# An attention and feed-forward block on 8 cores: leaving out the identity products between the first ten units of row scores

## The chip, the cores and the metric

One Trainium2 chip, 8 cores; each core computes one of the 8 sequences of the batch, and no core waits for another. The metric is the device time in microseconds of the slowest core. The engines are TensorE (PE in the rows, PEld its weight loads), VectorE (DVE), ScalarE (ACT), GpSimd (POOL) and SyncE (SP, here the issuer of the transfers).

## The reference, cut to what matters

```python
h = state_space_kernel(...)                # (8, 192, 512), from x
h = concatenate([h, txt], axis=1)          # 192 + 128 = 320 tokens of 512
h = h + attention(layernorm(h), Wq, Wk, Wv, Wo, bo)
h = h + ffn(layernorm(h), w_gate, w_up, w_down)   # ternary weights, 8-bit rows

# attention: 32 heads of 16, 8 key/value heads, 4 query heads share one
scores  = einsum('bhqd,bhkd->bhqk', q, k) / 4
weights = softmax(scores)
attn    = einsum('bhqk,bhkd->bhqd', weights, v)
```

## The kernel before

A core goes through three stages: the state-space kernel (to about 50 us of the profile), the attention (to about 150 us) and the feed-forward part. Every engine has its own program, written out in order, and semaphores join them. The order of the work around the change is the order in which each engine's program is written.

The softmax needs each query's largest score ahead of the exponentials. So the scores are made twice. First come the *rows*: `rows(r)` makes the scores of 256 (head, token) pairs against all 320 tokens, two matrix products (L467) into two banks of the accumulator memory, and `maximum(r)` on VectorE (L1248) reduces both to two columns of `maxima`. There are 40 such units r (4 pairs of key/value heads, 10 units each). Units use the banks in turns of two, so `rows(r)` waits (`s_mr >= r - 1`) until the maximum of unit r - 2 is done. After each five units TensorE turns ten columns of maxima (`transpose_maxima(g)`, L483), VectorE makes two parts of the negated shift of them (`shifts(g)`, L1255 and L1257, semaphore `s_nm`), and two transfers that SyncE issues bring them into the query operand.

Then come the scores again, with the keys on the partitions and the shift added: `scores(n, h)` (L496, L500), whose exponentials ScalarE takes (L864), and `weighted` (L518, L521), which multiplies the weights with the values. Scores of unit n run `LAG = 10` units behind the rows: in turn r of the loop stand `scores(r - 10, 0)`, the transposition if it is due, `rows(r)`, `scores(r - 10, 1)`.

In the first ten turns there are no scores yet. In turns 7, 8 and 9 (`VALUES_AT = 7`) stand the projections of the values (`project_values`, L445, four products of 128x128 in f32 each), which wait once for `s_nm >= 2`, the end of `shifts(0)`. They end with the semaphore `s_vp`; ScalarE waits for it ahead of its copy of the values (L839), loads the table of its exponential behind that copy, and takes the first exponential. In the other turns from 1 on, `keep_clock(bank[0], 2)` makes two products of the identity with itself (L376), whose result nobody reads: bank 0 is written anew by `scores`.

The first unit of rows waits for the query operands, which transfers assemble (`stack`, L330); the second one waits in addition for ScalarE's and VectorE's first pass over the last projection (`s_q1`, `s_r1`).

Of the kernel before, what the change touches and what calls it, by code (L numbers as in the profile page):

```python
# [44 lines left out]
GU = 5  # L45
# [73 lines left out]
def program(nc, I, out):  # L119
    ctx = ExitStack()  # L120
    with ctx:
# [103 lines left out]
        bank = [ps[:, k, :] for k in range(8)]  # L225
# [70 lines left out]
        with nc.Block() as block:  # L296
# [67 lines left out]
            def _(pe):  # L364
# [8 lines left out]
                def keep_clock(to, n):  # L373

                    for _ in range(n):
                        mm(to[:, 0:128], ident, ident, start=True, stop=True)  # L376
# [66 lines left out]
                def project_values(i):  # L443
                    for c in range(FC):
                        ins = mm(bank[VBANK][:, 128 * i:128 * i + 128], xT[:, c, 128 * i:128 * i + 128], wv[:, c, :], start=(c == 0), stop=(c == FC - 1))  # L445
                    return ins
# [5 lines left out]
                def rows(r):  # L452

                    p, unit = divmod(r, UNITS)
                    if unit == 0:
                        if p == 0:
                            pe.wait_ge(s_qp, 16 * len(QUERY_BY_POOL))
                        pe.wait_ge(s_qs[p], 16 * (TERMS if p else TERMS - len(QUERY_BY_POOL)))
                    if r == 1:

                        pe.wait_ge(s_q1, 5)
                        pe.wait_ge(s_r1, 5)
                    if r >= 2:
                        pe.wait_ge(s_mr, r - 1)
                    for k in range(2):
                        t = 2 * unit + k
                        ins = mm(bank[R0 + 2 * (r % 2) + k][:, 0:SEQ], qsf[p][0:KR, 128 * t:128 * t + 128], ks[0:KR, 2 * p + t // 10, :], start=True, stop=True)  # L467
                    ins.then_inc(s_m, 1)

                def transpose_maxima(g):  # L470
                    pe.wait_ge(s_mr, GU * (g + 1))
                    if g == 2:

                        pe.wait_ge(s_v, 1)
                    if g >= 3 and g % 2 == 1:

                        pe.wait_ge(s_oe, g - 2)
                    if g >= 4 and g % 2 == 0:

                        pe.wait_ge(s_an, NORMS * (g // 2 - 1))  # L480
                    if g == SCALE_DOWN - 1:
                        total(2, 3, bank[7 - g % 2][:, SEQ:])
                    tr(MT[g], mx[:, GT * g:GT * g + GT], ident).then_inc(s_mt, 1)  # L483

                def scores(n, h):

                    g, u = divmod(n, GU)
                    if n == 0 and h == 0:
                        pe.wait_ge(s_pad, 1)
                    if u == 0 and h == 0:  # L490
                        pe.wait_ge(s_sh[g], 32)
                    if n >= 1:
                        pe.wait_ge(s_e, 2 * n + h - 1)
                    o = bank[h][:, 0:SEQ]
                    if u < 4:
                        ins = mm(o, ks[0:KR + 2, g, 128 * (u // 2):128 * (u // 2) + 128], qs[g // 2][0:KR + 2, GRP * (g % 2) + 2 * (u % 2) + h, :], start=True, stop=True)  # L496
                    else:

                        for half in range(2):
                            ins = mm(o[64 * half:64 * half + 64], ks[0:KR + 2, g, HEAD:SEQ], qs[g // 2][0:KR + 2, GRP * (g % 2) + 2 * h + half, :], start=True, stop=True)  # L500
                    ins.then_inc(s_sc, 1)

                def weighted(p, gp, ch):

                    g = 2 * p + gp
                    if ch == 0 and not p:
                        pe.wait_ge(s_v, 1)
                    if ch == 0 and p:

                        pe.wait_ge(s_an, NORMS * p)  # L510
                    if ch == 0:

                        pe.wait_ge(s_nm, 2 * min(2 * p + 2 + gp, KVH))
                    pe.wait_ge(s_e, 2 * (UNITS * p + GU * gp + (2, 4, 5)[ch]))
                    for j in range(GRP):
                        o = bank[OA0 + gp][32 * j:32 * j + 32, 0:SEQ]
                        if ch < 2:
                            ins = mm(o, vt[:, ch, g, :], pr[p % 2][:, 2 * gp + ch, j, :], start=(ch == 0), stop=False)  # L518
                        else:
                            half = slice(64 * (j % 2), 64 * (j % 2) + 64)  # L520
                            ins = mm(o, vt[half, 2, g, :], pr[p % 2][half, 4, 2 * gp + j // 2, :], start=False, stop=True)  # L521
                    if ch == 2:
                        ins.then_inc(s_av, 1)

                def by_token(p):

                    pe.wait_ge(s_oe, 2 * p + 2)
                    pe.wait_ge(s_nm, 2 * min(2 * p + 4, KVH))
                    for i, t0 in enumerate(OUT_TOKENS):
                        half, k = (1, i - 1) if i else (0, 0)  # L530
                        for gp in range(2):
                            at = 256 * k + 128 * gp
                            ins = tr(bank[OA0 + half][:, at:at + 128], os_[p % 2][:, gp, t0:t0 + 128], ident)
                        if i != 1:
                            ins.then_inc(s_pv, 1)

                def turn_outputs(p):

                    for i, t0 in enumerate(OUT_TOKENS):
                        half = min(i, 1)  # L540
                        pe.wait_ge(s_no, 2 * p + half + 1)
                        ins = tr(bank[OA0 + half][:, t0:t0 + 128], no[p % 2][:, i, :], ident)
                        if i != 1:
                            ins.then_inc(s_to, 1)

                def project_out(t, pair):
                    a = aT[:, pair, TOK[t][0]:TOK[t][0] + 128] if t < 2 else aT2[:, pair, :]
                    return mm(bank[OUTB[t]], a, wo[:, pair, :], start=(pair == 0), stop=(pair == PAIRS - 1))  # L548

                def residual(t):  # L550

                    pe.wait_ge(s_rb, 3)
                    mm(bank[OUTB[t]], ident, (H0[:, 0, :], TX[:])[t], start=False, stop=False)
# [3 lines left out]
                for r in range(ALL + LAG + BY_TOKEN + TURN_OUT + 1):  # L557
                    n = r - LAG
                    if 0 <= n < ALL:
                        scores(n, 0)  # L560
                    if r > GU and r % GU == 1 and r < ALL + GU:
                        transpose_maxima(r // GU - 1)
                    if r < ALL:
                        rows(r)
                    if 0 <= n < ALL:
                        scores(n, 1)
                    if VALUES_AT <= r < VALUES_AT + 3:
                        if r == VALUES_AT:

                            pe.wait_ge(s_nm, 2)  # L570
                        ins = project_values(r - VALUES_AT)
                        if r == VALUES_AT + 2:
                            ins.then_inc(s_vp, 1)
                    elif 1 <= r < 2 * GU:
                        keep_clock(bank[0], 2)
                    for w in at.get(n, ()):
                        weighted(*w)
                    if n >= UNITS and n % UNITS == BY_TOKEN:
                        by_token(n // UNITS - 1)
                    if n >= UNITS and n % UNITS == BY_TOKEN + TURN_OUT:  # L580
                        turn_outputs(n // UNITS - 1)
                    for unit, t, pair in PROJECT_UNITS:
                        if n == unit:

                            pe.wait_ge(s_mr, ALL)
                            pe.wait_ge(s_wo, 16)
                            pe.wait_ge(s_an, NORMS * pair + NORMS)
                            project_out(t, pair)
                    if n == RESIDUAL_UNIT:
                        residual(0)  # L590
# [921 lines left out]
```

## Time and profile before

| | us |
|---|---|
| median of 3 runs (195.60, 195.61, 198.28) | 195.61 |
| the profiled execution's own time | 194.62 |
| its span (slowest core, core 3) | 192.7 |
| spans of the eight cores | 188.3 to 192.7 |
| TensorE busy (core 3) | 135.9 |
| VectorE busy | 128.5 |
| ScalarE busy | 122.5 |

Busy times are sums over an execution of stages with different limits. The profiled execution's time is 1.9 us over its span; what is worked out on the span is carried to the time with that distance. A granted clock of 1.00 is TensorE's 2.4 GHz, 0.50 is 1.2 GHz; a figure between the two in a stretch means that the clock changed within it.

### The profile page before, as it was taken

The numbers are of one execution on the slowest core, as the hardware profiler recorded it, in microseconds if no ns is written. First come the engines' busy times: TensorE is split into PE (matmuls) and PEld (weight loads), VectorE is DVE, ScalarE is ACT, GpSimd is POOL, SyncE is SP. The second block draws the span as 40 slices with busy tenths as digits, with TensorE's granted clock in tenths as the row PEclk, the third lists the DMA queues.
The fourth block names the chain that finished last, engine by engine and source line by source line (L and its number), as shares of the span: only waits on it lengthen the run. The fifth ranks groups of instructions, "written<-read, shape, count | busy, mean of one in ns | idle before, by whom it ended". The sixth has DMA issues, their size and how long they took to land.

```text
span 192.7 us, 3530 instructions; the slowest of 8 cores (188.3 to 192.7 us)
## 1 busy us (share of the span) xinstructions
PE 135.9 (71%) x1366; PEld 80.5 (42%) x1366; DVE 128.5 (67%) x267; ACT 122.5 (64%) x237; POOL 60.4 (31%) x72
## 2 busy tenths in 40 slices
PE   0004004646899930698899899899999999899970
PEld 0003003546899920487333433434434344345440
DVE  2999999967361430576886877965683848887740
ACT  4999999995534570594876757666554047678500
POOL 2002299995961400297069000000000322211000
PEclk9999999965559997579999999999999999999997
DMA  6899999940199999701200100000000000000030
GB/s 155 250 330 332 322 358 349 321 145 3 43 299 291 265 101 175 112 2 41 67 1 0 32 3 2 1 4 1 0 3 0 0 0 0 0 3 0 0 112 28
DMA packets 7794, 20.00 MB, mean 104 GB/s; under 512 B 1186, under 2 KB 4834, under 8 KB 5986
## 3 DMA queue, kind: packets, MB, share of 16 engines
q1 hardware_dynamic: 7586, 19.45, 36.0%
q0 software_dynamic: 192, 0.33, 1.6%
q8 instruction: 11, 0.18, 0.4%
q14 instruction: 5, 0.04, 0.1%
HBM read 16.49 MB, written 0.66 MB: 89 GB/s over the span
## 4 chain that ended last, share of the span: by engine, by line
PE 57%; ACT 15%; issue 7%; DMA 7%; DVE 6%; POOL 4%; POOLq 0%; DVEq 0%; ACTq 0%
PE banks L496 6%; PE banks L467 6%; PE banks L548 6%; PE banks L518 6%; PE banks L397 5%; DMA work<-work 5%; PE banks L413 4%; PE banks L521 3%; PE banks L632 3%; PE banks L653 3%; ACT work L719 3%; PE banks L376 2%; PE banks L500 2%; PE banks L636 2%; POOL work L981 2%
## 5 line engine op out<-in xcount | busy, mean ns | idle before, releaser
L1248 DVE TENSOR_REDUCE maxima<-banks 128x2 f32<-128x640 f32 x40 | 32.5, 817 | 8.8 <-PE banks L467 8.5
L467 PE MATMUL banks<-work 96*128 96x320 bf16 x80 | 19.0, 320 | 9.9 <-DMA work<-work 9.5
L864 ACT ACTIVATE raw_weights<-banks 128x320 f32<-128x320 f32 x40 | 16.0, 438 | 10.4 <-PE banks L496 7.1
L864 ACT ACTIVATE work<-banks 128x320 f32<-128x320 f32 x40 | 16.5, 438 | 7.1 <-PE banks L496 4.2
L376 PE MATMUL banks<-constants 128*128 128x128 f32 x44 | 9.0, 350 | 15.6 <-DVE moments L1113 15.6
L496 PE MATMUL banks<-work 98*128 98x320 bf16 x64 | 18.4, 304 | 2.0 <-DMA work<-attention_weights 0.8
L1027 POOL TENSOR_SCALAR row_scalars<-row_scalars 128x1 f32<-128x1 f32 x3 | 0.7, 230 | 50.3 <-DVE row_scalars L1319 50.3
L397 PE MATMUL banks<-work 128*32 128x16 f32 x528 | 10.6, 214 | 8.2 <-issue 6.5
L284 DVE TENSOR_TENSOR work<-work,banks 128x768 f32<-128x768 f32 x16 | 14.1, 942 | 2.2 <-PE banks L397 2.2
L748 ACT ACTIVATE quantised_weights<-raw_weights 128x2048 bf16<-128x2048 f32 x8 | 15.2, 1908 | 0.0
L376 PEld LDWEIGHTS banks<-constants 128*128 128x128 f32 x44 | 8.3, 262 | 16.2 <-issue 15.6
L632 PE MATMUL banks<-quantised_weights,raw_weights 128*128 128x512 bf16 x64 | 14.6, 379 | 0.6 <-DVE work L1366 0.5
L397 PEld LDWEIGHTS banks<-work 128*32 128x32 f32 x528 | 10.1, 156 | 8.9 <-issue 6.9
L413 PE MATMUL banks<-quantised_weights,attention_weights 128*128 128x128 f32 (+1 forms) x80 | 13.2, 334 | 0.0
L496 PEld LDWEIGHTS banks<-work 98*128 98x128 bf16 x64 | 5.9, 96 | 17.1 <-ACT work L864 6.8
L413 PEld LDWEIGHTS banks<-quantised_weights,attention_weights 128*128 128x128 f32 x80 | 12.9, 224 | 0.1
L467 PEld LDWEIGHTS banks<-work 96*128 96x128 bf16 x80 | 7.4, 102 | 12.7 <-DMA work<-work 9.7
L1234 DVE SCALAR_TENSOR_TENSOR work<-banks,work 128x320 f32<-128x320 f32 x5 | 2.5, 490 | 14.8 <-ACT work L812 14.8
L548 PE MATMUL banks<-attention_weights,raw_weights 128*128 128x512 f32 x24 | 12.0, 609 | 0.0
L874 ACT ACTIVATE raw_weights<-banks,row_scalars 128x512 f32<-128x512 f32 x10 | 6.8, 682 | 5.5 <-PE banks L632 4.6
L1022 POOL TENSOR_SCALAR quantised_weights<-raw_weights,inverse_weight_scales 128x2048 int16<-128x2048 f32 x4 | 7.8, 1971 | 7.6 <-DVE inverse_weight_scales L1169 7.6
L1011 POOL TENSOR_SCALAR quantised_weights<-raw_weights,inverse_weight_scales 128x2048 int16<-128x2048 f32 x3 | 5.9, 1974 | 13.4 <-DVE work L1238 13.4
(228 smaller groups left out, 310.6 us busy)
## 6 DMA issues: line engine op xcount, KB each, us to landing
raw_weights<-w_gate SPq DMA_DIRECT2D x4, 1024.0 KB, 12.8
raw_weights<-w_up SPq DMA_DIRECT2D x4, 1024.0 KB, 24.7
raw_weights<-w_down SPq DMA_DIRECT2D x4, 1024.0 KB, 9.9
work<-work SPq DMA_DIRECT2D x26, 80.0 KB, 6.3
attention_weights<-wq SPq DMA_DIRECT2D x1, 1024.0 KB, 18.6
attention_weights<-wo SPq DMA_DIRECT2D x1, 1024.0 KB, 30.1
out<-raw_weights SPq DMA_DIRECT2D x2, 256.0 KB
quantised_weights<-params SPq DMA_DIRECT2D x1, 384.0 KB, 4.4
```

What stands on the lines that cost most here:

```text
L284: return tt(SF[k % RING][u].rearrange("p g (j a q) -> p (g j) a q", j=HJ, a=NP), (cosq, sinq)[u][:, c, :].unsqueeze(2).to_broadcast(shape) ...
L376: mm(to[:, 0:128], ident, ident, start=True, stop=True)
L397: ins = mm(KP[NA * j:NA * j + NA, CH * k + i, :], SF[k % RING][u][:, i, NA * j:NA * j + NA], T[:, HJ * (CH * k + i) + j, :], start=(u == 0 ...
L413: ins = mm(bank[PROJ[n]][:, tokens], w, xT[:, c, tokens], start=(c == 0), stop=(c == FC - 1))
L467: ins = mm(bank[R0 + 2 * (r % 2) + k][:, 0:SEQ], qsf[p][0:KR, 128 * t:128 * t + 128], ks[0:KR, 2 * p + t // 10, :], start=True, stop=True)
L496: ins = mm(o, ks[0:KR + 2, g, 128 * (u // 2):128 * (u // 2) + 128], qs[g // 2][0:KR + 2, GRP * (g % 2) + 2 * (u % 2) + h, :], start=True, ...
L518: ins = mm(o, vt[:, ch, g, :], pr[p % 2][:, 2 * gp + ch, j, :], start=(ch == 0), stop=False)
L548: return mm(bank[OUTB[t]], a, wo[:, pair, :], start=(pair == 0), stop=(pair == PAIRS - 1))
L632: ins = mm(bank[b[n % 2]], xqT[t % 2][:, c, :], w[:, c, 512 * n:512 * n + 512], start=(c == 0), stop=(c == FC - 1))
L748: A(junk, raw_slot[slot], ACT.Abs, accum_out=acc[:, m, r:r + 1]).then_inc(s_abs, 1)
L864: A(dst, bank[h][:, 0:SEQ], ACT.Exp).then_inc(s_e, 1)
L1248: v.reduce_max(mx[:, 2 * r:2 * r + 2], ps[:, k:k + 2, 0:SEQ], axis=AX.X).then_inc(s_mr, 1)
```

## The change

The branch of the loop that called `keep_clock` in the turns 1 to 6 is gone. Nothing takes its place: the products of rows, the transposition and the projections of the values stand in the same order as before. The three other calls of `keep_clock`, ahead of the loop, stay.

```diff
@@ -571,8 +571,6 @@
                         ins = project_values(r - VALUES_AT)
                         if r == VALUES_AT + 2:
                             ins.then_inc(s_vp, 1)
-                    elif 1 <= r < 2 * GU:
-                        keep_clock(bank[0], 2)
                     for w in at.get(n, ()):
                         weighted(*w)
```

TensorE's program from the first rows to the last projection of values, before and after: L467 are the rows (two products a unit), L376 the identity products, L483 the transposition of the maxima, L445 the projections of the values.

```order
 L376 MATMUL banks<-constants 128x128 x4
+L467 MATMUL banks<-work 128x320 x12
+L483 MATMUL banks<-constants,maxima 10x128
 L467 MATMUL banks<-work 128x320 x4
-L376 MATMUL banks<-constants 128x128 x2
-L467 MATMUL banks<-work 128x320 x2
-L376 MATMUL banks<-constants 128x128 x2
-L467 MATMUL banks<-work 128x320 x2
-L376 MATMUL banks<-constants 128x128 x2
-L467 MATMUL banks<-work 128x320 x2
-L376 MATMUL banks<-constants 128x128 x2
```

What was six pairs of identity products between units 1 to 7 is now none; units 0 to 5 stand next to each other up to the transposition, and units 6 and 7 behind it.

## Rows read from the trace of the kernel before

**Rows 1.** Spans and mean granted clock of four of the eight cores.
```profile
core 0: 188.8 us, clock 0.922
core 1: 191.2 us, clock 0.969
core 3: 192.7 us, clock 0.923
core 6: 190.6 us, clock 0.959
```

**Rows 2.** The chain that ended last, core 3: start, duration in us, what.
```profile
79.69 0.69 PE banks L467 x2
80.39 0.85 PE banks L376 x4
...
84.55 0.56 PE banks L376 x4
85.11 0.27 PE banks L467 x2
85.38 0.45 PE banks L376 x4
...
86.93 1.02 PE banks L445 x8
...
89.39 0.91 PE banks L445 x8
...
90.32 0.48 ACT work L839
...
90.82 1.28 ACT L864
92.11 0.45 ACT work L864
```

**Rows 3.** TensorE of core 3 in order of time: start, duration, what, idle before.
```profile
81.03 0.74 PE L467 MATMUL banks<-work 96*128 96x320 bf16 x2
81.57 1.06 PE L376 MATMUL banks<-constants 128*128 128x128 f32 x4
...
91.10 0.30 PE L496 MATMUL banks<-work 98*128 98x320 bf16 x1 [0.81 <-DMA work<-attention_weights]
```

**Rows 4.** VectorE of core 3 in order of time, same columns.
```profile
80.60 0.82 DVE L1248 TENSOR_REDUCE maxima<-banks 128x2 f32<-128x640 f32 x1
81.81 0.82 DVE L1248 TENSOR_REDUCE maxima<-banks 128x2 f32<-128x640 f32 x1 [0.40 <-PE banks L467]
83.20 0.82 DVE L1248 TENSOR_REDUCE maxima<-banks 128x2 f32<-128x640 f32 x1 [0.56 <-PE banks L467]
...
86.16 0.27 DVE L1255 TENSOR_SCALAR attention_weights<-banks 10x128 bf16<-10x128 f32 x1
86.46 0.28 DVE L1257 SCALAR_TENSOR_TENSOR attention_weights<-banks,attention_weights 10x128 bf16<-10x128 f32 x1
```

**Rows 5.** Core 3 by stretch: length, busy by engine, then granted clock, DMA share, GB/s.
```profile
79.00:80.00 1.00, 0.57 (x3) 0.22 (x3) 0.94 (x2) 0.44 (x3) 0.00 (x0) 0.50 0.83 146
...
84.00:85.00 1.00, 1.00 (x8) 0.91 (x6) 0.44 (x2) 1.00 (x5) 1.00 (x2) 0.67 0.00 0
```

**Rows 6.** Core 1: second unit of rows on TensorE, a stretch, and the copy of values.
```profile
77.65 0.69 PE L467 MATMUL banks<-work 96*128 96x320 bf16 x2 [0.43 <-DVE work L1234]
83.00:84.00 1.00, 1.00 (x7) 0.81 (x7) 0.44 (x2) 1.00 (x4) 1.00 (x1) 0.58 0.00 0
88.83 0.48 ACT L839 COPY work<-banks 128x384 f32<-128x384 f32 x1 [3.42 <-PE banks L445]
```

**Rows 7.** Core 6, the same three.
```profile
76.15 0.69 PE L467 MATMUL banks<-work 96*128 96x320 bf16 x2 [0.43 <-DVE work L1234]
79.00:80.00 1.00, 1.00 (x9) 0.83 (x8) 0.49 (x2) 1.00 (x4) 1.00 (x2) 0.81 0.06 15
85.97 0.48 ACT L839 COPY work<-banks 128x384 f32<-128x384 f32 x1 [2.06 <-PE banks L445]
```

**Rows 8.** Core 0: the copy of values, and two stretches in which its clock changed.
```profile
84.11 0.48 ACT L839 COPY work<-banks 128x384 f32<-128x384 f32 x1 [2.10 <-PE banks L445]
87.00:88.00 1.00, 0.99 (x6) 0.31 (x4) 0.97 (x3) 0.91 (x3) 0.00 (x0) 0.90 0.41 101
94.00:95.00 1.00, 1.00 (x11) 0.29 (x4) 0.30 (x1) 0.02 (x1) 1.00 (x1) 0.69 0.02 3
```

## The prediction

> **What bounds the kernel now.** I began with the spans of the cores [rows 1]: the time is that of the slowest core, core 3, and the others end up to 4.4 us earlier. Next I read the chain of waits on core 3 from the second unit of rows to the first exponential [rows 2]. The reader is to see that all of it from 79.69 to 90.30 is TensorE, that the six groups of identity products stand in it, and that it goes on from the last projection of values over ScalarE's copy (90.32) and table load (90.82) to the first exponential (92.11). The first scores of the second kind are no part of it: TensorE made them at 91.10, after 0.81 us of waiting for the transfer of the shifts [rows 3], 1.0 us ahead of that exponential.
>
> So the number to follow is the start of the copy of values, C. What comes behind C does not vary much: from C to the end core 1 takes 191.2 - 88.8 = 102.4 us and core 3 192.7 - 90.3 = 102.4 [rows 1, 2, 6]; three other cores read the same. Cores 6 and 0 take 190.6 - 86.0 = 104.6 and 188.8 - 84.1 = 104.7 [rows 1, 7, 8], a seventh core likewise. On core 0 the clock is at 0.50 from within 87 to 88 to within 94 to 95 [rows 8]; that stretch is the difference, 2.3 us. One microsecond of C is thus one of the span, and a fall of the clock behind C costs 2.3.
>
> Last I read the clock. On core 3 TensorE runs without a break from 79.69, and its clock rises from 1.2 to 2.4 GHz at about 84.67 (two thirds of the stretch 84 to 85 are at 0.50) [rows 2, 5]. On core 1 the run begins at 77.65 and the clock rises at 83.84, on core 6 at 76.15 and 79.38 [rows 6, 7]. From the begin of the run to the rise it is 3.2 us (core 6) to 6.2 us (core 1), 5.0 on core 3, and 4.5 in the mean of all eight.
>
> **The change part by part.** I count from 79.69 on core 3, where the rows of unit 1 begin. C is then at +10.6.
>
> *Removed.* The identity products of the turns 1 to 6 take 0.85 us a turn in the three at the low clock (four instructions of 0.21), 0.56 in the one in which it rises, and 0.45 in the two behind [rows 2]: 3 x 0.85 + 0.56 + 2 x 0.45 = 4.0 us, all in the chain.
>
> *What is late next.* VectorE. A maximum takes 0.82 us [rows 4], and the two products of a unit are at the low clock 0.53 us apart from what follows them (81.03 to 81.57, rows 3). With two pairs of banks unit r + 2 starts when the maximum of unit r ends, and its own maximum can start 0.78 us after its products did (81.03 to 81.81) [rows 3, 4]. With 0.05 for the semaphore (an estimate), that is 0.83, against 0.82 of the maximum between: the two are level, and a unit takes 0.83 us where it took 1.39 (81.81 to 83.20). The maximum of unit 1 starts at 80.60, +0.9; unit 5's ends at 0.9 + 4 x 0.83 + 0.82 = +5.0. The transposition of the first maxima begins at the end of unit 4's maximum, +4.25, and is over before that. The two shift instructions then take 0.57 (86.16 to 86.74) [rows 4]: +5.6. The projections of values wait for them and start at +5.7, where they started at +7.2 (86.93) [rows 2]. So the first half of the change gains 1.5 us, not 4.0.
>
> *What it costs.* Those projections and the rows between took 86.93 to 90.30, 3.4 us, at the high clock. At the low clock the same form of product (128x128, f32) takes 0.21 us an instruction in the identity products [rows 2]: 8 x 0.213 = 1.7 us a group, three groups, and two units of rows at 0.53 [rows 3], 6.2 us in all. C is then at 5.7 + 6.2 = +11.9, 1.3 us later than before. That is one end; the other is all of it at the high clock, 5.7 + 3.3 = +9.0, 1.6 us earlier.
>
> *Between the ends.* It depends on when the clock rises. In units 2 to 5 TensorE now works 0.53 us in each 0.83 and waits in the rest, so I let no rise come from them: at 79 to 80, with 0.57 busy, it was at 0.50 [rows 5]. From the transposition at +4.25 it runs without a break: rows 6 and 7 fill the time to +5.7, then come the values. With the delays above (3.2 to 6.2, mean 4.5) the clock rises at b = +7.45 to +10.45, in the mean +8.75. What is left then goes at twice the rate, C = b + (11.9 - b) / 2: +9.7 to +11.2, in the mean +10.3. I take the mean, 0.3 us ahead of the +10.6 of before. The transfer of the shifts lands 4.4 us after they are made (86.74 to 91.10) [rows 3, 4], so now at +10.0. The exponential comes 1.8 us behind C, at +12.1, and does not wait for it.
>
> The Trainium skill, "TensorE: Matmul & The Clock Gate", Part 1 (the HAM clock gate), says that the throttled clock is the default state and that activity of the array is what releases it. That speaks against this change: by it alone, what was removed was the activity that brought the high clock ahead of the values, and they would run at the low clock, +1.3 us. The trace agrees as to the order of events: on all eight cores the rise comes within the run that the identity products keep unbroken.
>
> *Elsewhere.* VectorE, ScalarE and GpSimd get no other work. ScalarE had been idle for 2.1 to 3.4 us when the copy of values came [rows 6, 7], more than C can come forward. The three cores whose clock fell behind C had C at +9.8, the earliest of the eight; whether any falls now is a matter of where its rise came, and is in the rivals.
>
> *Sum.* Core 3: 79.69 + 10.3 + 102.4 = 192.4 against 192.7. Core 1, next in line: 77.65 + 10.3 + 102.4 = 190.4. With 1.9 us around the span that is 194.3 for the profiled execution, which was 194.62; the median is 195.6, and I take the same difference from it: **195.3 us**.
>
> **The rivals.**
>
> *The clock stays low.* TensorE, now idle a third of the time at the start, gets its high clock only after the values, and goes into the first scores at 1.2 GHz. For it: on cores 0 and 6 the clock was low for 6.8 us in the stretch of rows and scores, although TensorE hardly paused. Against it: the values are 5 us of unbroken work. Price: C at +11.9 (+1.3) and the 2.3 us of a low stretch behind it, 199.2; if the low stretch begins at C and not 3.7 us later as on core 0, another 3.7 x 2.3 / 6.8 = 1.25, 200.5. It decides from the point where the rise comes later than +11.9. This is the side of slower.
>
> *A rise in the values, and a fall in the first scores*, on the slowest core, as cores 0 and 6 had it. The pause between the values and the first exponential stays as it was, and the clock may fall over it. 195.3 + 2.3 = 197.6. For it: three of eight cores had it. Against it: those were the three with the earliest rise, and the 0.8 us of waiting for the shifts is gone.
>
> *The rows alone raise the clock*, or one more unit of busy time counts and it is up when the values start: C at +9.0, 1.6 us earlier, 194.0. For it: the share of busy time in the rows is 64%, not nothing. Against it: core 1 stayed low for 6.2 us at 100%.
>
> *The change does nothing*, since TensorE was not the bound there: excluded by the chain, in which the products stand [rows 2]; but it comes out as the forecast does.
>
> **How the numbers follow.** Rise within the values: 0.65, 195.3, own range 194.4 to 196.4 (C from +9.7 to +11.2, and 0.2 for the runs). Fall behind it: 0.10, 197.6. Rows alone: 0.10, 194.0. Low clock throughout: 0.15, 199.2 to 200.5. The range reaches from 193.8 to 198.2 and leaves out the last case and a little of each end. A difference of under 2%, 3.9 us, is about what a measurement of this kernel cannot tell from none: faster than 191.7 none of the cases is, 0.02; slower than 199.5 is the upper half of the last one, 0.09; the rest, 0.89, is within it.
>
> **What would show it.** No L376 behind the first rows; maxima of units 2 to 5 next to each other at 0.83 us; the first projection of values at about +5.7 with instructions of 0.21 us, the last one with 0.11; the clock at 0.50 until within them; the copy of values at +9.7 to +11.2, most cores within 0.8 us of before; C to the end 102.4. Wrong would be: a clock at 0.50 behind the copy of values on the slowest cores (then 199), a rise ahead of the values (then 194), or a distance from C to the end other than 102.4 or 104.7.

## The result

The changed kernel took 196.42 us in the median of 12 runs (195.52 to 199.03), the kernel before 195.68 in the same series; the ratio is 1.0079, with an interval of 1.0041 to 1.0116. Forecast was 195.3, 0.3 us less than before; measured is 0.7 us more. The number lies in the range, the sign is wrong. Runs on another chip, below, gave 1.0056 (1.0014 to 1.0098). In some executions, about a third of those on the chip of experiments 1 to 4, one die had a lower clock, whatever the kernel: medians in us take these in, means, spreads and shares leave them out, ratios leave out in addition every run over 1.5% above its kernel's fastest, and of the one profile that has such a die only cores 4 to 7 are read.

**The profile after.** The page of the changed kernel shows core 4, the slowest one:

```profile
span 194.8 us, 3478 instructions; the slowest of 8 cores (189.9 to 194.8 us)
...
PEclk9999999965569996558559999999999999999998
```

The clock line (40 slices of 4.9 us) is low in the sixteenth to eighteenth slice, the wait ahead of the rows and the rows themselves, as it was on core 3 of before. It is low once more in the twentieth and twenty-first, and that is new. The spans of four cores answer to [rows 1]:

```profile
core 1: 191.5 us, clock 0.899
core 4: 194.8 us, clock 0.892
core 5: 190.7 us, clock 0.907
core 6: 189.9 us, clock 0.961
```

Now TensorE of core 4, in order of time. The second unit of rows begins at 77.50; all times with a plus are counted from there.

```profile
77.50 1.36 PE L467 MATMUL banks<-work 96*128 96x320 bf16 x4 [0.43 <-DVE work L1232]
79.28 1.44 PE L467 MATMUL banks<-work 96*128 96x320 bf16 x4 [0.42 <-DVE maxima L1246]
80.91 0.71 PE L467 MATMUL banks<-work 96*128 96x320 bf16 x2 [0.19 <-DVE maxima L1246]
...
83.05 2.07 PE L445 MATMUL banks<-attention_weights,quantised_weights 128*128 128x128 f32 x8
...
89.11 0.30 PE L496 MATMUL banks<-work 98*128 98x320 bf16 x1
91.17 0.34 PE L496 MATMUL banks<-work 98*128 98x320 bf16 x1 [1.77 <-ACT work L862]
```

TensorE now waits for VectorE in the rows (0.42 and 0.19 us in brackets), and the values start at 83.05, +5.55, where they began at +7.2 [rows 2]. The last line is the one that matters: behind the first two units of scores there is one pause of 1.77 us. VectorE of the same core answers to [rows 4]; its maxima stand next to each other, five in 4.09 us:

```profile
78.40 4.09 DVE L1246 TENSOR_REDUCE maxima<-banks 128x2 f32<-128x640 f32 x5
82.41 0.27 DVE L1253 TENSOR_SCALAR attention_weights<-banks 10x128 bf16<-10x128 f32 x1
82.71 0.28 DVE L1255 SCALAR_TENSOR_TENSOR attention_weights<-banks,attention_weights 10x128 bf16<-10x128 f32 x1
```

The chain of core 4 from the values on answers to [rows 2]:

```profile
85.65 1.71 PE banks L445 x8
...
87.89 0.97 PE banks L445 x8
88.89 0.48 ACT work L837
89.39 1.28 ACT L862
90.68 0.45 ACT work L862
91.17 0.34 PE banks L496
```

The second group of values takes 1.71 us, the low clock, and the third 0.97. The copy of values starts at 88.89, +11.4. Three stretches of core 4 (length, busy by engine, then granted clock, DMA share, GB/s) show the clock's changes:

```profile
87.00:88.00 1.00, 1.00 (x6) 0.82 (x6) 0.07 (x1) 0.00 (x0) 1.00 (x2) 0.55 0.61 154
91.00:92.00 1.00, 0.82 (x4) 0.55 (x5) 0.24 (x1) 0.89 (x3) 0.00 (x0) 0.66 0.00 0
101.00:102.00 1.00, 1.00 (x9) 0.20 (x8) 0.82 (x1) 0.44 (x1) 1.00 (x1) 0.72 0.00 0
```

It rose to 2.4 GHz at 87.9 (0.55), within the last group of values, fell to 1.2 at 91.3 (0.66) and came back at 101.6 (0.72): 10.2 us at the low clock in the stretch of rows and scores. From the copy of values to the end it is 194.8 - 88.9 = 105.9 us, against the 102.4 of a core without a fall.

On core 4 the fall follows the pause at once. On core 1 of the same profile the pause ends at 88.90 and the clock falls at 91.2, 2.3 us later, in unbroken work:

```profile
88.90 0.31 PE L496 MATMUL banks<-work 98*128 98x320 bf16 x1 [1.77 <-ACT work L862]
91.00:92.00 1.00, 1.00 (x6) 0.35 (x5) 1.00 (x2) 0.84 (x4) 0.00 (x0) 0.60 0.09 21
```

Over the eight cores of the profiled executions:

| | before | changed | changed, second chip |
|---|---|---|---|
| rise of the clock | +3.2 to +6.2 | +8.0 to +10.4 | +7.4 to +10.0 |
| values start | +6.3 to +7.7 | +5.5 to +5.6 | +5.5 to +5.6 |
| copy of values, mean | +10.4 | +10.7 | +10.4 |
| copy of values, range | +9.8 to +11.2 | +10.2 to +11.4 | +10.0 to +11.2 |
| cores whose clock fell behind the copy | 3 | 3 | 3 |
| from copy to end on those | 104.7 | 104.9, 104.9, 105.9 | 104.8, 106.3, 106.3 |
| on the others | 102.4 | 102.4 | 102.3 to 102.4 |
| from the second unit of rows to the end, with a fall | 114.5 | 115.1 to 117.3 | 114.8 to 116.3 |
| the same, without one | 112.4 to 113.6 | 112.8 to 113.4 | 112.7 to 113.6 |

The last two lines show where the loss sits. In these profiles as many cores of eight fall in either kernel. In the one before they are those with the earliest copy, +9.8 to +9.9, so that a fall puts them at most 0.9 us behind the latest of the others. In the changed kernel they have the copy at +10.0 to +11.4, half of them stay low for 10.2 us in place of 6.8, and they end up to 3.9 us behind the latest of the others.

More is in the clocks that every run lists for every core. In the changed kernel 32% of the cores (12 runs, first chip) and 25% (12 runs, second chip) had a mean clock under 0.915; in three series of the kernel before, of 14 to 29 runs, it was 9, 10 and 12%. This share tells of all the time at the low clock and is no count of falls: a late rise adds to it as well, and the three cores that fell in the profile of before stand at 0.922 to 0.959.

### The profile page after: what moved, and what is told of

Read it like the earlier page. It is cut to its first block, busy times and chain, and to the rows that moved or that the text cites. A ratio compares the mean times of both kernels' runs of the same rounds, so it can differ in the third digit from the quotient of the medians.

```text
span 194.8 us, 3478 instructions; the slowest of 8 cores (189.9 to 194.8 us)
## 1 busy us (share of the span) xinstructions
PE 138.7 (71%) x1338; PEld 78.2 (40%) x1342; DVE 128.6 (66%) x267; ACT 122.7 (63%) x237; POOL 60.5 (31%) x72
## 4 chain that ended last, share of the span: by engine, by line
PE 58%; ACT 15%; DVE 7%; issue 7%; DMA 6%; POOL 4%; POOLq 0%; DVEq 0%; ACTq 0%
PE banks L467 7%; PE banks L496 6%; PE banks L518 6%; PE banks L548 6%; PE banks L397 5%; DMA work<-work 4%; PE banks L413 4%; PE banks L651 4%; PE banks L521 3%; PE banks L630 3%; ACT work L717 2%; PE banks L445 2%; PE banks L500 2%; PE banks L634 2%; DMA quantised_weights<-params 2%
## 5 line engine op out<-in xcount | busy, mean ns | idle before, releaser
L1246 DVE TENSOR_REDUCE maxima<-banks 128x2 f32<-128x640 f32 x40 | 32.5, 818 | 11.8 <-PE banks L467 11.4
L467 PE MATMUL banks<-work 96*128 96x320 bf16 x80 | 22.4, 371 | 8.1 <-DMA work<-work 7.1
L862 ACT ACTIVATE work<-banks 128x320 f32<-128x320 f32 x40 | 16.6, 438 | 10.5 <-PE banks L496 7.5
L862 ACT ACTIVATE raw_weights<-banks 128x320 f32<-128x320 f32 x40 | 16.1, 437 | 10.4 <-PE banks L496 7.1
L496 PE MATMUL banks<-work 98*128 98x320 bf16 x64 | 19.6, 332 | 2.1 <-ACT work L862 1.8
L397 PE MATMUL banks<-work 128*32 128x16 f32 x528 | 10.5, 213 | 8.0 <-issue 6.4
L376 PE MATMUL banks<-constants 128*128 128x128 f32 x20 | 3.8, 345 | 16.4 <-DVE moments L1111 16.4
L467 PEld LDWEIGHTS banks<-work 96*128 96x128 bf16 x80 | 7.7, 110 | 14.4 <-DMA work<-work 7.3
L1020 POOL TENSOR_SCALAR quantised_weights<-raw_weights,inverse_weight_scales 128x2048 int16<-128x2048 f32 x4 | 7.8, 1976 | 10.3 <-DVE inverse_weight_scales L1167 10.3
L376 PEld LDWEIGHTS banks<-constants 128*128 128x128 f32 x20 | 3.3, 246 | 16.5 <-issue 16.4
L384 PE MATMUL banks<-constants,work 128*128 128x128 f32 x4 | 1.1, 434 | 12.3 <-DVE work L1185 12.3
## 6 DMA issues: line engine op xcount, KB each, us to landing
raw_weights<-w_down SPq DMA_DIRECT2D x4, 1024.0 KB, 10.1
```

What stands on the lines that cost most here:

```text
L397: ins = mm(KP[NA * j:NA * j + NA, CH * k + i, :], SF[k % RING][u][:, i, NA * j:NA * j + NA], T[:, HJ * (CH * k + i) + j, :], start=(u == 0 ...
L862: A(dst, bank[h][:, 0:SEQ], ACT.Exp).then_inc(s_e, 1)
L1020: g.tensor_scalar(q_piece[2][r].bitcast(I16), raw_slot[r], inv[:, 2:3], 1.0, ALU.mult, ALU.mult).then_inc(s_w1[2], 1)
L1246: v.reduce_max(mx[:, 2 * r:2 * r + 2], ps[:, k:k + 2, 0:SEQ], axis=AX.X).then_inc(s_mr, 1)
```

## The experiments

Eleven runs follow, of ten kernels, the changed one among them. They stand in three series on three chips (experiments 1 to 4; 5 to 8; 9 to 11), each with its own runs of the kernel before. Each stretch of identity products is written `keep_clock(bank, n)`. All of the kernels compute the whole of the reference.

Theory A: the loss is in falls of the clock behind the values; the change makes them more frequent and longer. Theory B: the values at the low clock are the loss, on every core.

### 1. Three products in the pause behind the first scores

```diff
                     if 0 <= n < ALL:
                         scores(n, 1)
+                    if n == 0:
+                        keep_clock(bank[OA0], 3)
```

> The changed kernel with one addition: three products of the identity with itself in turn 10, behind the first two units of scores, in the pause in which TensorE waits for the first exponential (into a bank that is free there). Theory A (the loss is a fall of the clock in the first scores, on the cores whose clock rose late or early in the values): no core falls any more, the copy of values stands at +10.2 to +11.4 behind the second unit of rows as in the changed kernel, and from the copy to the end it is 102.4 us (up to 102.7, if the products last longer than the pause) on all eight cores where it was 104.9 and 105.9 on three. The slowest core gains up to 2 to 3 us, the time goes to 194 to 195, 1 to 2 us under the changed kernel and about 0.5 to 1 under the kernel before. Theory B (the loss is the low clock during the projections of values alone): falls or not, the time stays at 196.4, since the slowest core is the one with the latest copy.

Measured: ratio to before 0.9998 (0.9947 to 1.0049). Level with before, then, where 0.5 to 1 us less and no fall on any core was expected. The changed kernel did not run on this chip, and the intervals of its own ratios (1.0014 to 1.0098, 1.0041 to 1.0116) overlap with this one. In the profile two of eight cores still fell, those with the copy at +10.1 and +10.2; the two cores that had their rise about as late as core 4 above (+10.2 and +10.3) did not. Core 5, one of those that fell, has a rest of 1.10 us of pause:

```profile
87.53 0.83 PE L376 MATMUL banks<-constants 128*128 128x128 f32 x6
89.46 0.31 PE L496 MATMUL banks<-work 98*128 98x320 bf16 x1 [1.10 <-ACT work L864]
```

So theory A missed with this number of products; whether more of them stop the falls is experiment 6. Theory B missed as well, since the slowest core, this core 5, is one that fell and has one of the earliest copies.

### 2. One product in each gap, where before had two

```diff
                     elif 1 <= r < 2 * GU:
-                        keep_clock(bank[0], 2)
+                        keep_clock(bank[0], 1)
```

> The kernel before with one product of the identity in each of the six gaps where it had two (half of the change). At the low clock a unit is then 0.53 + 0.43 = 0.96 us of unbroken work, in place of 1.39 (before) and 0.83 with pauses (changed). Theory A (what counts is how early the unbroken work begins and how much of it stands ahead of the values): the clock rises 3.2 to 6.2 us after the second unit of rows as before, mostly ahead of the values; the values start at +5.7 to +6.2 and the copy of values stands at +9.0 to +9.8 where it was +10.4 in the mean before and +10.7 changed. The time goes down by about 1 us against before, to 194.7, less if the early copy brings falls of the clock behind it (104.7 in place of 102.4 to the end). Theory B (each product costs its own time and nothing else): half way between the two kernels, 196.0.

Measured: ratio 1.0053 (1.0005 to 1.0101). The copy of values stands at +9.2 to +9.9, +9.5 in the mean, 0.9 us ahead of the kernel before, as expected. And the time is no better, where 194.7, 1 us less, was expected: four of eight cores fell behind it, with 104.5 to 106.0 to the end. The slowest is core 0, with a span of 192.0 us; its copy of values:

```profile
86.01 0.48 ACT L839 COPY work<-banks 128x384 f32<-128x384 f32 x1 [1.82 <-PE banks L445]
```

192.0 - 86.0 = 106.0. The first half of theory A held (an early copy), and the caveat in its expectation ate the gain. The interval holds the time of theory B too; what theory B does not explain is a copy 0.9 us earlier without a gain.

### 3. and 4. A high clock ahead of the rows

```diff
-                keep_clock(bank[3], 4)
+                keep_clock(bank[3], 28)
```

> The kernel before with 28 in place of 4 products of the identity ahead of the loop, in the 7 to 9.5 us in which TensorE waits for the transfers of the query operands: 24 x 0.22 = 5.4 us more at the high clock, all inside that wait. Both theories expect the clock at 1.00 when the rows begin. A unit of rows with its two products then takes 0.72, less than VectorE's 0.82, so the values start at +5.6 and run at the high clock: the copy of values at +9.0 where it was +9.8 to +11.2. The slowest core gains 1.4 us in the mean and up to 2: time 194.2. Theory A adds: a pause of 0.9 us or more then stands between the last projection and the transfer of the shifts, and some cores fall behind it (+2.3), which would eat the gain and leave the time at 195 to 196.

Measured: ratio 1.0052 (0.9998 to 1.0106), within what theory A had forecast (195 to 196). That the clock would be at 1.00 when the rows begin held on some of the cores only. Three of eight kept the high clock through all the rows and had the copy at +8.7, the best that was seen. On the five others it fell between -1.8 and +0.5, for 3.4 us on four and 6.8 on one. Seven of the eight cores fell behind the copy. Core 5 is one of the three that had been high; its copy is at 83.91 and its span 189.9 us, 106.0 from one to the other. Two stretches of it:

```profile
85.00:86.00 1.00, 0.00 (x0) 0.00 (x0) 0.15 (x1) 0.99 (x2) 0.91 (x1) 1.00 0.56 154
86.00:87.00 1.00, 0.81 (x4) 0.55 (x5) 0.21 (x1) 0.89 (x3) 0.00 (x0) 0.66 0.33 83
```

A microsecond with no TensorE at all, and in the next one the clock falls (0.66). The other two cores with the copy at +8.7 have the same pause: on core 3 the clock fell 2.1 us behind it, on core 0 not at all.

> The changed kernel with the same 24 more products ahead of the loop: the clock is at 1.00 when the rows begin, and no identity products stand between them. If the rows alone (two products of 0.27 in 0.82 us at the high clock, 33 percent) keep the clock up, the copy of values is at +9.0 and the time is that of the run with both, 194.2. If they do not, the clock falls during units 2 to 6 or in the values; then the copy is at +10.5 to +12 as in the changed kernel, and the time 196 to 197. I expect the fall on most cores. It also tells what the identity products are worth when the clock is high at the start: the difference to the run with both.

Measured: ratio 0.9994 (0.9929 to 1.0059). On cores 4 to 7 the clock fell between -1.6 and +1.4 and rose again at +8.2 to +9.6; the copy stood at +10.4 to +11.0, like in the changed kernel. The fall came on most cores, as expected, but on three of the four it came ahead of the rows or in their first unit, so there they had no high clock to keep; only on core 6 (+1.4) did it fall while rows alone ran. None of these four cores fell later. The interval is too wide to place the kernel between the others.

### 5. The changed kernel again

> The changed kernel once more, beside the others on one chip, with the spans and clocks of all cores of every run. Theory A (late rises of the clock, and falls behind them on single cores): against the kernel before, 0.7 us slower; core spans spread more widely than before, and more than a quarter of the cores have a mean clock under 0.915 against a tenth before (22 undisturbed runs of before on this chip: 9 percent). Theory B (the low clock in the values delays every core alike): all cores are later by about the same and the spread stays at 1.6 us.

Measured: 196.36 us against 195.11, ratio 1.0056 (1.0014 to 1.0098). The mean of the core spans over all runs is 191.1 us against 191.0 of before, and their spread (standard deviation) 1.9 against 1.5. So a core is in the mean hardly later; it is the slowest of eight that is. That speaks for theory A and not B. Of the cores 25% had a clock under 0.915, against 10% of before.

### 6. Six products in the pause

```diff
+                    if n == 0:
+                        keep_clock(bank[OA0], 6)
```

> The changed kernel with six products of the identity behind the first two units of scores, 1.3 us at the high clock, where three (0.7 us) kept the cores with a late rise (+10.3) up but not those that rose at +7.6 to +7.9, whose pause lasts from +10.6 to +12.4. Theory A: now no core falls, all have 102.4 (up to 102.6) from the copy of values to the end, the spread of the core spans goes to 1.3 us or less, and the slowest core is 1.5 to 2.5 us ahead of the changed kernel, 1 us ahead of before. Theory B: level with the changed kernel.

Measured: 192.92 us against 196.36 of the changed kernel and 195.11 of before, ratio to before 0.9911 (0.9875 to 0.9947); more than was expected. No core falls: 102.3 to 102.4 from the copy to the end on all eight, and the spread of the core spans is 1.1 us. The copy is where it was, +10.0 to +11.3, +10.7 in the mean. Core 5, the slowest (191.7 us, copy at 89.33), had its rise at +10.3 like core 4 of the changed kernel:

```profile
89.69 1.50 PE L376 MATMUL banks<-constants 128*128 128x128 f32 x12
91.62 0.31 PE L496 MATMUL banks<-work 98*128 98x320 bf16 x1 [0.43 <-ACT work L864]
```

This is the run that settles it: 3.4 us between the medians (2.8 by the ratios 1.0056 and 0.9911) for 1.5 us of products whose results nobody reads.

### 7. The kernel before with the same six

> The kernel before (two products in each gap) with six in the pause behind the first two units of scores. Theory A: the falls that three of eight cores had (104.7 to the end) are gone, all at 102.4 to 102.6; the copy of values stays at +9.8 to +11.2. The slowest core gains 0.5 to 1 us against before. Against the changed kernel with six in the pause it tells what the removed products are worth when no clock falls behind: the mean of the copy was +10.4 with them and +10.7 without, so 0.3 us.

Measured: 193.07 us, ratio 0.9911 (0.9875 to 0.9947), no fall, 102.3 to 102.6. The difference between this and the run above is the change itself with the falls taken away: 193.07 against 192.92, none that the intervals (0.7 us each way) can tell. The copy is at +10.7 in the mean of both. The falls cost the kernel before 195.11 - 193.07 = 2.0 us, the changed one 196.36 - 192.92 = 3.4 (1.7 and 2.8 by the ratios). The difference, 1.4 us (1.1), is what the change costs on this chip.

In the mean of all cores the six products took the same off both kernels: 191.0 to 189.3 here, 191.1 to 189.4 in the changed one. So, taken over all cores, the falls do not cost more in the changed kernel; they weigh more on the slowest one. That they are more frequent, as theory A has it, is not shown. The share of cores under 0.915 does not show it either: with six products in the pause, and no fall in either profile, it is still 10% in the changed kernel and 0 in this one, so that part of the 25% is the late rise and no fall.

### 8. and 9. One product in each gap, and six in the pause

> One product of the identity in each of the six gaps and six in the pause behind the first two units of scores. Theory A: the copy of values at +9.2 to +9.9 as with one product alone (0.9 us ahead of both kernels), and no falls behind it (four of eight cores had them with one product alone, 104.5 to 106.0 in place of 102.4). The slowest core 1.5 to 2 us ahead of the kernel before: this is the version that should beat both. Theory B, by which falls do not matter: level with one product alone.

Measured: 191.97 us against 195.11, ratio 0.9854 (0.9801 to 0.9907). The gain, 3.1 us between the medians, is more than the 1.5 to 2 expected. The copy at +9.1 to +9.7, no fall on any core. The slowest core of the profile is core 1, 190.8 us. Its second unit of rows, then a stretch with the rise of the clock, then its copy of values:

```profile
78.72 0.69 PE L467 MATMUL banks<-work 96*128 96x320 bf16 x2 [0.43 <-DVE work L1236]
```

```profile
84.00:85.00 1.00, 1.00 (x7) 0.87 (x6) 0.97 (x4) 1.00 (x4) 1.00 (x1) 0.60 0.00 0
```

```profile
88.42 0.48 ACT L841 COPY work<-banks 128x384 f32<-128x384 f32 x1 [1.94 <-PE banks L445]
```

78.72 + 9.7 + 102.4 = 190.8. With a rise at 84.8, +6.1, it has the copy 1.5 us earlier than core 1 of before, which rose at +6.2 [rows 6].

> The version with one product of the identity in each gap and six in the pause, a second time, since the first comparison had six runs: 1.4 percent ahead of the kernel before (3 us), the copy of values at +9.1 to +9.8 and 102.3 to 102.6 to the end on all eight cores.

Measured: 192.38 us against 195.69, ratio 0.9842 (0.9799 to 0.9886). The copy was at +9.1 to +9.5, with 102.3 to 102.4 to the end. This version is about 1.5% ahead of the kernel before in both series.

### 10. The same with 28 products ahead of the loop

> The same with 28 in place of 4 products of the identity ahead of the loop. With 28 alone three of eight cores kept the high clock through the rows and had the copy of values at +8.7; on the five others it fell for 3.4 or 6.8 us, at the begin of the rows. If one product in a gap is enough to keep it up, the copy stands at +8.7 on some cores and at +9.1 to +10 on those where it fell late, up to 1 us later than without. I expect the slowest core within 0.5 us of the version without the 28, either way: what is gained on some cores is lost on those on which the clock falls after the rows began.

Measured: 192.06 us, ratio 0.9842 (0.9799 to 0.9886), level with the run without the 28. One core of eight kept the high clock and had the copy at +8.7; on seven it fell for 3.4 or 6.8 us around the second unit, with the copy at +9.1 to +9.8.

### 11. Two products in the first three gaps, none in the last three, six in the pause

```diff
-                    elif 1 <= r < 2 * GU:
+                    elif 1 <= r < 4:
                         keep_clock(bank[0], 2)
```

> Two products of the identity in each of the first three gaps alone (turns 1 to 3), none in the last three, six in the pause behind the first scores. TensorE is then unbroken from the second unit of rows for 4.2 us, has pauses in units 4 and 5, and is unbroken again from the transposition. If it counts where the products stand (theory A), the cores whose clock rises within 3.2 to 4.5 us have the copy of values at +9.0 to +9.8, and those whose rise would have come later (up to +6.2 with all products) get it only in the values, with the copy at +10.2 to +11.8: the slowest core is as late as with no products at all or later, 193 to 193.5, although half of the products are there. If only their number counts, it is at +9.9 in the mean like one product in each gap, 192.0.

Measured: 193.89 us, ratio 0.9948 (0.9906 to 0.9990). It is slower than one product in each gap, with the same six products in all, by 1.5 us, and no better than none at all (192.92 on the other chip). The copy is at +9.7 to +11.6. I had expected two groups, with the late one from a rise in the values; that is one core, the slowest, with the rise at +9.2 and the copy at +11.6. On four others the clock rose at +4.6 to +5.6, ahead of the first pause or within it, with the copy at +10.5, since the values start at +6.9 to +7.0 there: three units of 1.39 us had been spent first. The three that rose at +2.9 to +4.0 had the copy at +9.7 to +10.2 where +9.0 to +9.8 was expected. So where the products stand does count, but for most cores through the time that they take, not through a missed rise.

## Why the prediction was wrong

**What held.** The chain was read rightly: the copy of values is what the end follows, at 102.3 to 102.6 us on every core without a fall, in all the kernels (one core of experiment 1 has 102.9). The rows became VectorE's, the values start at +5.55 (forecast +5.7), the first values run at the low clock with 0.21 us an instruction, and the clock rises in them: +7.4 to +10.4 on 16 cores, in the mean +8.7 (forecast +7.45 to +10.45, mean +8.75).

**The copy of values, +10.3.** Measured is +10.7 and +10.4, the mean of both +10.55, against the +10.4 of before. The formula C = b + (11.9 - b) / 2 left out what comes behind the last instruction: 0.2 us until its result is there. On core 4 it gives 11.15 with b = +10.4, and measured is 11.4. With it the gain of 0.3 us is gone. Most of that gain had another source: the mean over cores, +10.3, was set against core 3's own +10.6 and not against the mean of before, +10.4, which would have left 0.1. Experiments 6 and 7 agree as far as they can: with the falls taken away, the two kernels are level, and 0.3 us is less than their intervals tell.

**The fall behind the values, 0.10.** This is the step that failed. It is the second rival, and it is what happened, on three of eight cores in both profiles of the changed kernel, and on the slowest core in both. Three things were wrong in it.

It said that the pause between the values and the first exponential "stays as it was", and against a fall that "the 0.8 us of waiting for the shifts is gone". It is not gone. On core 6 of the kernel before there were two pauses, 0.81 us for the shifts and 0.80 for the exponential, with scores and rows between them:

```profile
86.74 0.30 PE L496 MATMUL banks<-work 98*128 98x320 bf16 x1 [0.81 <-DMA work<-attention_weights]
86.88 0.43 PE L467 MATMUL banks<-work 96*128 96x320 bf16 x2
87.15 0.30 PE L496 MATMUL banks<-work 98*128 98x320 bf16 x1
88.25 0.31 PE L496 MATMUL banks<-work 98*128 98x320 bf16 x1 [0.80 <-ACT work L864]
```

The first exponential comes 1.8 us behind the copy in both kernels. With the shifts there in time, the scores and rows follow the values at once, and both pauses become one of 1.77 us, in place of 0.80. Experiments 1 and 6 show that this pause is what the falls hang on: with all 1.77 us of it 17 of 36 cores fell (both profiles of the changed kernel, experiments 2 to 4), with 1.10 us left two of eight, with 0.43 none, and in the six profiles with six products there, 48 cores, no clock falls behind the copy.

Its other argument against was that the cores that fell had been those with the earliest rise. In the changed kernel they were again the ones with the earliest rise, +7.4 to +8.1, and in addition the one with the latest, +10.4: the slowest core of the first profile.

And its price was 2.3 us, from cores 0, 6 and 7, where the low stretch lasts 6.8 us [rows 8]. In the changed kernel it is 2.4 to 2.5 for stretches of 6.8 us and 3.5 to 4.0 for those of 10.2 us.

**Mean and maximum.** The forecast put the mean of the copy on the slowest core. The time is the maximum over eight cores, and each has its own rise. With a chance of 3 in 8 for a core to fall, the slowest one mostly is a core that fell, or that rose late. The chance of the case should have been taken for any of eight cores and not for one. Experiment 5 has this in numbers: 0.1 us in the mean of the cores, 1.25 us between the medians of the slowest.

**The other rivals.** The rows alone did not raise the clock on any core. The clock did not stay low until behind the values on any core either; the latest rise was +10.4 on core 4, 1.0 us ahead of the end of its values, and it came together with a fall.

**What stays open.** Why a core falls over the pause and its neighbour does not: in the changed kernel those that fell had their rise at +7.4 to +8.1 or at +10.4, and those with +8.2 to +10.0 did not. It goes with the time from the rise to the pause, but no run set that time. Nor does the fall follow the pause at a fixed distance: on the six cores it came 3.4 or 6.8 us behind the rise, and 0.1 to 2.3 us behind the end of the pause. Why the low stretch is 10.2 us on three cores and 6.8 on the other three is open too. That two pauses of 0.8 us are milder than one of 1.77 was not tried by itself.

## What to carry to other kernels

Products that nobody reads have two uses here, and they have to be kept apart: those ahead of work bring the clock up and cost their own time (one in each gap had the values copied about 1 us earlier than two, and than none); those in a pause kept it up and cost nothing here, where they were shorter than the pause. Before filler is taken out, look behind it for the place where TensorE then waits longest in one piece. And where the time is that of the slowest of several cores, put the chance of a bad case on any of them.

## What the runs showed of the hardware

With the clock at 2.4 GHz, a single pause of 1.77 us among rows and scores was followed by 6.8 to 10.2 us at 1.2 GHz on 6 of 16 cores of the changed kernel, at a cost of 2.4 to 4.0 us each; the fall came up to 2.3 us behind the end of the pause, in unbroken work. With six 128x128 products in f32, 1.5 us, in that pause it came on none of 48 cores in six profiles.
